# A Mamba layer with a feed-forward block: scan in one piece, output projection step by step

### Which function is being tuned?

```python
xz = einsum('bld,ed->ble', x, W_in); xc, z = split(xz, 2)
xc = silu(causal_depthwise_conv(xc, conv_w) + conv_b)
xp = einsum('bld,ed->ble', xc, W_x)            # B_in (16), C (16), dt (1)
delta = softplus(xp[..., -1:] * w_dt + b_dt)
dA  = exp(delta[..., None] * A)                # A = -exp(A_log), [2048, 16]
dBx = (delta * xc)[..., None] * B_in[:, :, None, :]
h = dA_t * h + dBx_t;  y_t = sum_n h * C_t     # scan over 2048 positions
y = (y + D_param * xc) * silu(z)
x1 = layernorm(x + einsum('ble,de->bld', y, W_out))
x2 = layernorm(x1 + ffn(x1))                   # second stage, unchanged
```

### What does the change do?

The dA and dbx buffers go from four of 8 states to two of 16 states, and each operation on a half becomes one on the whole. The output projection waits for each step's ybuf columns in place of the whole loop. On ScalarE the statistics of the previous chunk come after the first dA, the transposes are evacuated in steps 2 to 5, the projection in steps 6 to 12, and xp in step 13. GpSimd computes the first half of vv ahead of the store and the cast.

```diff
@@ -348,10 +348,10 @@
     crep = [tsb(f"crep{j}", [P, NST * T], BF16) for j in range(2)]
     dtrep = [tsb(f"dtrep{j}", [P, T], F32) for j in range(2)]
     delta = [tsb(f"delta{j}", [P, T], F32) for j in range(8)]
-    dA = [tsb(f"dA{j}", [P, 8 * T], FP16) for j in range(4)]
-    dbx = [tsb(f"dbx{j}", [P, 8 * T], BF16) for j in range(4)]
+    dA = [tsb(f"dA{j}", [P, NST * T], FP16) for j in range(2)]
+    dbx = [tsb(f"dbx{j}", [P, NST * T], BF16) for j in range(2)]
     hc = tsb("hc", [P, NST * T], BF16)
-    fixb = [tsb(f"fixb{j}", [P, 8], F32) for j in range(2)]
+    fixb = tsb("fixb", [P, NST], F32)
     scar = tsb("scar", [P, NDT * NST], F32)
     gtmp = tsb("gtmp", [P, T], F32)
     ybuf = [tsb(f"ybuf{j}", [P, NDT * T], BF16) for j in range(2)]
@@ -366,24 +366,24 @@
     def it_bk(i):
         return i // NCH, i % NCH
 
-    def emit_wout(t, i):
+    def emit_wout_kt(t, i, kt):
         par = i % 2
-        ev.wait(t, f"dloop_{i}")
-        if i > 0:
+        ev.wait(t, f"ydt_{i}_{kt}")
+        if kt == 0 and i > 0:
             for grp in range(4):
                 ev.wait(t, f"woev_{i - 1}_{grp}")
-        for kt in range(NDT):
-            jj = i * NDT + kt
-            ev.wait(t, f"wold_{jj}")
-            for grp in range(4):
-                tM, nh = grp // 2, grp % 2
-                jx = t.matmul(ps_wo[grp][:],
-                              ybuf[par][:, kt * T + tM * P:kt * T + (tM + 1) * P],
-                              wout_ring[jj % 2][:, nh * 512:(nh + 1) * 512],
-                              start=(kt == 0), stop=(kt == NDT - 1))
-            ev.inc(jx, "pe", 1)
-            ev.mark(f"woK_{jj}", "pe")
-        ev.mark(f"wo_{i}", "pe")
+        jj = i * NDT + kt
+        ev.wait(t, f"wold_{jj}")
+        for grp in range(4):
+            tM, nh = grp // 2, grp % 2
+            jx = t.matmul(ps_wo[grp][:],
+                          ybuf[par][:, kt * T + tM * P:kt * T + (tM + 1) * P],
+                          wout_ring[jj % 2][:, nh * 512:(nh + 1) * 512],
+                          start=(kt == 0), stop=(kt == NDT - 1))
+        ev.inc(jx, "pe", 1)
+        ev.mark(f"woK_{jj}", "pe")
+        if kt == NDT - 1:
+            ev.mark(f"wo_{i}", "pe")
 
     def emit_ln1_evac(v, i):
         par = i % 2
@@ -531,11 +531,7 @@
                                 in_=bc_scr[par][2 * NST:2 * NST + 1].broadcast_to([P, T]))
                 ev.inc(j, "gr", 16)
                 ev.mark(f"rep_{i}", "gr")
-                if i > 0:
-                    emit_y1st(g, i - 1)
-                if i + 1 < n_iters:
-                    emit_xcast(g, i + 1)
-                for h in range(2):
+                def vhalf(h):
                     ev.wait(g, f"deltaH_{i}_{h}")
                     ev.wait(g, f"siluxc_{i}_{h * 8 + 7}")
                     if i >= 2 and h == 0:
@@ -547,6 +543,12 @@
                     j = g.drain()
                     ev.inc(j, "gc", 1)
                     ev.mark(f"vH_{i}_{h}", "gc")
+                vhalf(0)
+                if i > 0:
+                    emit_y1st(g, i - 1)
+                if i + 1 < n_iters:
+                    emit_xcast(g, i + 1)
+                vhalf(1)
             if n_iters > 0:
                 emit_y1st(g, n_iters - 1)
             g.wait_ge(ev.sem("gy0"), ev.cnt["gy0"])
@@ -613,9 +615,11 @@
                 ev.inc(jx, "pe", 1)
                 ev.mark(f"xp_{i}", "pe")
                 if i > 0:
-                    emit_wout(t, i - 1)
+                    for kt in range(NDT):
+                        emit_wout_kt(t, i - 1, kt)
             if n_iters > 0:
-                emit_wout(t, n_iters - 1)
+                for kt in range(NDT):
+                    emit_wout_kt(t, n_iters - 1, kt)
 
         @blk.scalar
         def _(s):
@@ -696,18 +700,16 @@
                 ev.mark(f"deltaH_{i}_{h}", "ac")
 
             def emit_dA(i, dt):
-                for nh in range(2):
-                    jh = (i * NDT + dt) * 2 + nh
-                    da_t = dA[jh % 4]
-                    if jh >= 4:
-                        ev.wait(s, f"scan_{jh - 4}")
-                    for n8 in range(8):
-                        n = nh * 8 + n8
-                        jx = s.activation(da_t[:, n8 * T:(n8 + 1) * T], delta[dt % 8][:],
-                                          AF.Exp,
-                                          scale=a_sb[:, dt * NST + n:dt * NST + n + 1])
-                    jx = ev.inc(jx, "ac", 1)
-                    ev.mark(f"dA_{jh}", "ac")
+                jd = i * NDT + dt
+                da_t = dA[jd % 2]
+                if jd >= 2:
+                    ev.wait(s, f"scan_{jd - 2}")
+                for n in range(NST):
+                    jx = s.activation(da_t[:, n * T:(n + 1) * T], delta[dt % 8][:],
+                                      AF.Exp,
+                                      scale=a_sb[:, dt * NST + n:dt * NST + n + 1])
+                jx = ev.inc(jx, "ac", 1)
+                ev.mark(f"dA_{jd}", "ac")
 
             if n_iters > 0:
                 prep_tails(0)
@@ -720,24 +722,24 @@
 
             for i in range(n_iters):
                 nxt = i + 1 if i + 1 < n_iters else None
-                if i > 0:
-                    emit_lnstat(s, i - 1)
                 for dt in range(NDT):
                     if dt == 8:
                         prep_delta_half(i, 1)
                     emit_dA(i, dt)
+                    if dt == 0 and i > 0:
+                        emit_lnstat(s, i - 1)
                     if nxt is not None:
                         if dt == 0:
                             prep_tails(nxt)
-                        if dt < 4:
-                            for j2 in range(4 * dt, 4 * dt + 4):
+                        if 2 <= dt < 6:
+                            for j2 in range(4 * (dt - 2), 4 * (dt - 2) + 4):
                                 prep_trev(nxt, j2)
-                        elif dt <= 10:
+                        elif 6 <= dt <= 12:
                             sched = [5, 5, 5, 5, 4, 4, 4]
-                            m0 = sum(sched[:dt - 4])
-                            for mm in range(m0, m0 + sched[dt - 4]):
+                            m0 = sum(sched[:dt - 6])
+                            for mm in range(m0, m0 + sched[dt - 6]):
                                 prep_evac(nxt, mm)
-                        if dt == 12:
+                        if dt == 13:
                             prep_xpev(nxt)
                 if nxt is not None:
                     prep_delta_half(nxt, 0)
@@ -757,53 +759,39 @@
                     if dt % 8 == 0:
                         ev.wait(v, f"vH_{i}_{dt // 8}")
                         ev.wait(v, f"zsil_{i}_{dt // 8 * 8 + 7}")
-                    jh0 = (i * NDT + dt) * 2
-                    ev.wait(v, f"dA_{jh0}")
-                    ev.wait(v, f"dA_{jh0 + 1}")
-                    for nh in range(2):
+                    jd = i * NDT + dt
+                    ev.wait(v, f"dA_{jd}")
+                    jx = v.tensor_tensor(
+                        dbx[jd % 2][:].rearrange("p (n t) -> p n t", n=NST),
+                        vv[par][:, dt * T:(dt + 1) * T].unsqueeze(1)
+                        .broadcast_to([P, NST, T]),
+                        brep[par][:].rearrange("p (n t) -> p n t", n=NST),
+                        OP.mult)
+                    v.drain()
+                    if k > 0:
                         jx = v.tensor_tensor(
-                            dbx[(jh0 + nh) % 4][:].rearrange("p (n t) -> p n t", n=8),
-                            vv[par][:, dt * T:(dt + 1) * T].unsqueeze(1)
-                            .broadcast_to([P, 8, T]),
-                            brep[par][:, nh * 8 * T:(nh + 1) * 8 * T]
-                            .rearrange("p (n t) -> p n t", n=8),
+                            fixb[:],
+                            dA[jd % 2][:].rearrange("p (n t) -> p n t", n=NST)[:, :, 0],
+                            scar[:, dt * NST:(dt + 1) * NST],
                             OP.mult)
-                    v.drain()
-                    if k > 0:
-                        for nh in range(2):
-                            jx = v.tensor_tensor(
-                                fixb[nh][:],
-                                dA[(jh0 + nh) % 4][:].rearrange("p (n t) -> p n t", n=8)[:, :, 0],
-                                scar[:, dt * NST + nh * 8:dt * NST + nh * 8 + 8],
-                                OP.mult)
                         v.drain()
-                        for nh in range(2):
-                            jx = v.tensor_tensor(
-                                dbx[(jh0 + nh) % 4][:].rearrange("p (n t) -> p n t", n=8)[:, :, 0],
-                                dbx[(jh0 + nh) % 4][:].rearrange("p (n t) -> p n t", n=8)[:, :, 0],
-                                fixb[nh][:], OP.add)
-                    for nh in range(2):
-                        jx = v.memset(dA[(jh0 + nh) % 4][:]
```

(42 more changed lines are left out.)

### What does the profiler show before the change?

How to read it: one execution, slowest core, us unless ns; L and a number is a source line. 1 busy time by engine, 2 the same in 40 slices (tenths; PEclk the granted TensorE clock), 3 DMA queues, 4 the chain that set the end, 5 groups by cost and what they waited for, 6 DMA issues and landing times.

```text
span 8459.8 us, 67583 instructions; the slowest of 8 cores (8350.0 to 8459.8 us)
## 1 busy us (share of the span) xinstructions
PE 3701.7 (44%) x18720; PEld 1917.6 (23%) x18720; DVE 4774.8 (56%) x5289; ACT 3235.3 (38%) x8279; POOL 359.8 (4%) x514
## 2 busy tenths in 40 slices
PE   4446414234251432515234251432410178787888
PEld 2223303123030321303123130312300022222222
DVE  1000779797786979779797787979779400000000
ACT  4442445353353534435353453534443122211222
POOL 0000000000000000000000000000000000000000
PEclk9999757667565666656566565656755588888988
DMA  3575313123131322323123131322310333232332
GB/s 83 114 128 155 110 52 103 58 78 111 52 97 43 103 78 60 110 55 100 53 86 105 46 110 43 103 67 68 112 46 0 75 95 95 90 90 78 104 100 92
DMA packets 591436, 707.97 MB, mean 84 GB/s; under 512 B 421359, under 2 KB 421359, under 8 KB 552160
## 3 DMA queue, kind: packets, MB, share of 16 engines
q1 hardware_dynamic: 561024, 608.48, 23.7%
q0 software_dynamic: 30048, 95.17, 6.3%
HBM read 707.33 MB, written 71.84 MB: 92 GB/s over the span
## 4 chain that ended last, share of the span: by engine, by line
DVE 24%; PE 22%; DVEq 15%; DMA 14%; ACT 8%; issue 5%; POOLq 1%; another core or an unknown queue 1%; ACTq 0%; POOL 0%; SPq 0%
DVE hc L790 10%; DVEq L795 9%; PE ps_h L982 6%; PE ps_xz L584 6%; DMA w1s_r<-win1s_scr 4%; DMA wout_r<-woutT_scr 4%; DMA w_r<-w2T_scr 3%; PE ps_oB L1014 3%; ACT dA L706 3%; DVE dbx L764 3%; PE ps_wo L380 3%; DVE hc L808 2%; DVE hc L803 2%; DVEq L771 2%; DVEq L807 2%
## 5 line engine op out<-in xcount | busy, mean ns | idle before, releaser
L790 DVE TENSOR_TENSOR_SCAN hc<-dA,dbx 128x2048 bf16<-128x2048 f16 x512 | 2238.5, 4414 | 20.6 <-issue 2.3
L706 ACT ACTIVATE dA<-delta,a_sb 128x256 f16<-128x256 f32 x4096 | 1678.2, 495 | 1075.4 <-DVE hc L790 1071.8
L380 PE MATMUL ps_wo<-wout_r,ybuf 128*128 128x512 bf16 x1024 | 361.4, 497 | 2285.4 <-DVE ybuf L820 2091.2
L584 PE MATMUL ps_xz<-xT,w1s_r 128*128 128x256 bf16 x8192 | 1103.4, 301 | 282.3 <-ACT xc L659 134.0
L764 DVE TENSOR_TENSOR dbx<-vv,brep 128x2048 bf16<-128x2048 bf16 x512 | 604.5, 1222 | 902.5 <-ACT dA L706 683.7
L584 PEld LDWEIGHTS ps_xz<-xT,w1s_r 128*128 128x128 bf16 x8192 | 857.6, 107 | 497.5 <-issue 314.6
L380 PEld LDWEIGHTS ps_wo<-wout_r,ybuf 128*128 128x128 bf16 x1024 | 100.3, 113 | 2541.1 <-issue 2510.7
L600 PE MATMUL ps_xz<-xT,win_r 128*128 128x256 bf16 x2048 | 406.9, 375 | 532.2 <-ACT zsil L667 343.0
L803 DVE TENSOR_TENSOR hc<-hc,crep 128x2048 bf16<-128x2048 bf16 x512 | 608.2, 1230 | 20.1 <-issue 1.5
L1014 PE MATMUL ps_oB<-w_r,h_sb 128*128 128x512 bf16 x2048 | 516.9, 398 | 89.7 <-DMA w_r<-w2T_scr 74.9
L982 PE MATMUL ps_h<-y1T,w1t_sb 128*128 128x512 bf16 x2048 | 513.8, 396 | 11.7 <-DVE su_sb L1100 11.0
(11 more groups left out here) (114 smaller groups left out, 3771.4 us busy)
## 6 DMA issues: line engine op xcount, KB each, us to landing
w1s_r<-win1s_scr SPq DMA_DIRECT2D x256, 1024.0 KB, 5.2
w_r<-w2T_scr SPq DMA_DIRECT2D x512, 256.0 KB, 3.1
win_r<-winT_scr SPq DMA_DIRECT2D x256, 256.0 KB, 2.9
wout_r<-woutT_scr SPq DMA_DIRECT2D x256, 256.0 KB, 2.6
win1s_scr<-p_stage SPq DMA_DIRECT2D x64, 256.0 KB, 2.4
brep<-bc_scr POOLq DMA_DIRECT2D x16, 1024.0 KB, 7.7
crep<-bc_scr POOLq DMA_DIRECT2D x16, 1024.0 KB, 11.7
out<-outsb SPq DMA_DIRECT2D x32, 512.0 KB, 3.4
```

Source lines behind the costliest of these rows:

```text
L380: jx = t.matmul(ps_wo[grp][:], ybuf[par][:, kt * T + tM * P:kt * T + (tM + 1) * P], wout_ring[jj % 2][:, nh * 512:(nh + 1) * 512], start=( ...
L584: jx = t.matmul(pst[:], w1s_ring[jj % 2][:, (k4 * NKD + kt) * P:(k4 * NKD + kt + 1) * P], xT[par][:, kt * TE + 1 + k4:kt * TE + 1 + k4 + T ...
L706: jx = s.activation(da_t[:, n8 * T:(n8 + 1) * T], delta[dt % 8][:], AF.Exp, scale=a_sb[:, dt * NST + n:dt * NST + n + 1])
L790: jx = v.tensor_tensor_scan(hc[:, nh * 8 * T:(nh + 1) * 8 * T], dA[(jh0 + nh) % 4][:], dbx[(jh0 + nh) % 4][:], 0.0, OP.mult, OP.add)
```

### How fast was the old version?

| what | before |
|---|---|
| median of 2 runs | 8497.8 us (8484.59 to 8511.02) |
| the profiled execution | 8462.54 us |
| its span on the slowest core, core 7 | 8459.8 us |
| span of the cores | 8350.0 to 8459.8 us |
| VectorE busy | 4774.8 us (56%) |
| TensorE busy | 3701.7 us (44%) |
| ScalarE busy | 3235.3 us (38%) |
| GpSimd busy | 359.8 us (4%) |
| mean granted clock, core 7 | 0.708 of full speed |

### What happened to the run time?

Run time went down by 8.1%.

The changed kernel takes 7767.68 us (median of 11 runs, 7739.32 to 7821.99) against 8458.93 us of the kernel before in the same comparison (10 runs, 8438.04 to 8511.02). The ratio is 0.9188, with a 95% interval of 0.9159 to 0.9216.

What follows compares the result with a forecast made beforehand. The prediction took VectorE to set the pace in the first stage. From 8498 us it took 680 for boundaries and 65 for joined halves, and added 120 for new stalls: near 7870 us, range 7760 to 8020.

Steps and rivals of the forecast that it cites:

- the start: Time of the kernel before from which the forecast subtracted its gains: 8498 us.
- The main cause: Boundary between chunks: output projection groups start with their own steps, so most of VectorE's 35.7 us wait there goes.
- The room for it: TensorE before the steps end: about 81 us left after the input projection, against 35 us for 16 projection groups.
- The second term: Boundary between chunks: GpSimd's products, 11.0 us, leave the path because their inputs are ready before it.
- The boundary: VectorE's gap between chunks: 57.8 us falls to 14 us, gaining 43 us each, 680 us in all.
- The term for joined halves: VectorE's steps: seven fewer small instructions save 0.2 to 0.3 us per step, some 65 us over 256 steps.
- The charge for new stalls: First stage: ScalarE has less lead from later evacuations and whole-scan dA waits; 8 us per iteration, about 120 us.

### Why was the prediction right?

**The forecast was 7870 us, with 7760 to 8020 as its range; 7767.68 us is inside it, at its lower edge.** It forecast a gain of 628 us from 8498 us, and 691 us were measured. Of the 102 us between the forecast and the measured time, 39 us are the start: over more runs the kernel before took 8458.93 us.

**The main cause was named rightly: the output projection leaves the boundary between chunks.** Before, its 64 matmuls began when all 16 steps of a chunk were done, and VectorE waited about 35.7 us for them, 568.1 us over the kernel. After, each group of four begins with its own step, and VectorE waits 2.3 us, 35.8 us in all. With only this wait set back to the end of the loop, the kernel took 8333.37 us, ratio 0.9798 against 0.9188. With only this part put into the kernel before, it took 7948.75 us, ratio 0.9369: a gain of 6.3% (about 536 us) out of a whole of 8.1%, or 78%.

**The room for it was read rightly.** The prediction argued that the input projection, moved two steps later, would still end about 81 us before the steps do, with 35 us of projection to catch up. In the trace after it ends at 2396.8, and the steps at 2477.9: 81 us. TensorE waits for steps 14 and 15. Its waits for weights in the first stage grew from 166.3 us to 290.2 us, with one of 10.4 us; at this boundary they cost nothing, since it catches up all the same.

**The second term was right: GpSimd's products leave the boundary too.** About 11 us stood there for vv = delta * xc, which the first step needs. After, it is ready. The boundary was forecast at 14 us and measures 13.6 us; the sum for all boundaries was forecast at 680 us, and VectorE's waits for the projection and for the products fell by 532.3 + 141.9 = 674 us. Two moves were needed for the smaller part. With the first half of vv late again the kernel took 7966.74 us, about 139 us more. With the statistics ahead of the first dA again, dA for step 0 is made after them and VectorE waits 4.84 us at the boundary: 7805.27 us, about 61 us more by ratios whose intervals overlap; the first stage, from its first step to its last, was 67 us longer (median of 8 cores). The prediction counted that wait as gone without naming the move that removes it.

**The term for joined halves was too small.** It said 0.2 to 0.3 us per step, 65 us in all. A step between undisturbed neighbours went from 18.89 us (2708.11 to 2727.00) to 18.47 us (2682.46 to 2700.93), 0.42 us for seven instructions, 107 us over 256 steps. That is 60 ns for an instruction less. The Trainium skill ("Perfetto Trace Analysis", section "Optimizing Scalar/DVE Operations") gives about 60 ns of data-access overhead per VectorE instruction on SBUF; the steps agree. The gain in operations is small because the scan's cost goes by elements: two of 128x2048 took 8.74 us and one of 128x4096 takes 8.69 us.

**The charge for new stalls was mis-sized, and half its reason was wrong.** The prediction charged 8 us per iteration, 120 us, to two causes: the evacuations now around the second delta half, and dA that waits for a whole scan. The waits for dA grew by 68.3 us, and 89.8 us of the 102.1 us after (without the kernel's first wait) stand in front of one step of each chunk, step 9. It comes just behind the second delta half. But the evacuations lay around that half before, too: in steps 4 to 10, against 6 to 12 now, and the second delta half comes ahead of the dA of step 8. With the evacuations two steps earlier again the waits for dA were 94.5 us, at other steps, and the ratio of 0.9183 did not move; the first stage was 26 us shorter (median of 8 cores). So the move costs some 26 us, by one execution of each kernel, but it does not make the waits for dA. Joining the halves does: with halves of dA, dbx and the operations back, these waits fell to 25.9 us, below the 34.8 us of the kernel before.

The timelines of one chunk show how. With halves ScalarE refills the first buffer during the second half of the scan and has only 3.3 us of dA left when the scan ends; with whole buffers it has 6.5 us, and enters the evacuations later. This is the step in the timeline of the kernel after, first ScalarE and then VectorE (start us, busy us, operation, count, idle before it):

```profile
2657.40 6.49 ACT L708 ACTIVATE dA<-delta,a_sb 128x256 f16<-128x256 f32 x16
```

```profile
2663.98 2.29 DVE L764 TENSOR_TENSOR dbx<-vv,brep 128x4096 bf16<-128x4096 bf16 x1 [3.74 <-ACT dA L708]
```

Count from the end of the scan of step 4, which releases the last dA ahead of the evacuations. With whole buffers the dA of step 9 is ready after 86.8 us, and VectorE wants it after 83.2 us. With halves it is ready after 84.4 us and wanted after 85.4 us. So of the 4.7 us between a wait and none, some 2.5 us are ScalarE's later refill, and 2.2 us are VectorE, which comes earlier because its steps are shorter; no run separates the two. By VectorE's rows, joining the halves gained about 138 us (108.7 busy, 29.1 in short gaps) and gave 93 us back (74.8 of waits for dA, 18.6 for the second half of vv). With the halves back the kernel took 7897.34 us, about 97 us more by the ratio, but its first stage was only 47 us longer (median of 8 cores). The rows fit the latter; the difference stays open.

**A price was missed: vv beside VectorE.** The prediction took GpSimd's products off the path for nothing. They now run in a step of VectorE, which takes 20.87 us (2438.35 to 2459.22) in place of 18.47 us; with vv back at the boundary VectorE's busy time was 38.4 us lower. That is most of the reason why busy time fell by only 53.8 us, where joining the halves is worth 108.7 us of it.

**What makes the sum come out.** -680 became -674, -65 became -107, +120 became +68, and +38 was missing: -675 us in place of -625 us. That the total is only 50 us off is in part luck: two terms were too cautious, by 42 and 52 us, and the missing price and the boundary took 44 us of that back. The spans of the two profiled cores differ by 660 us, and by about 685 us without the 24 us by which the waits in the feed-forward stage were longer on the second one, so some 10 us stay without a term.

### What carries over to other kernels?

When an engine waits at the end of a loop for a consumer that only accumulates over the steps, look at how long that consumer's engine had been idle: if it is longer than the consumer's work, a mark per step takes all but the last part of it off the path, here 119 us of idle time against 35 us of work, and 35.7 us down to 2.3 us per chunk. What stood beside the long wait then ends last, so look at each row behind it (here the products on GpSimd, then the first dA) and move those in the same change. Joining two half buffers into one saved a fixed cost per instruction here, but it also took away the early refill; read the lead of the engine that fills them before counting on the first alone.

### What did the runs show of the hardware that was not expected?

GpSimd and VectorE slow each other, and not evenly. The timeline of the kernel after, in the step in which vv is computed and, from 2694.49 on, in a quiet one (start us, busy us, engine, line, operation, count, idle before it):

```profile
2441.35 8.69 DVE L785 TENSOR_TENSOR_SCAN hc<-dA,dbx 128x4096 bf16<-128x4096 f16 x1
...
2445.47 13.31 POOL L540 TENSOR_TENSOR vv<-delta,xc 128x256 bf16<-128x256 f32 x8 [36.76 <-ACT delta L697]
...
2450.61 2.67 DVE L794 TENSOR_TENSOR hc<-hc,crep 128x4096 bf16<-128x4096 bf16 x1
...
2454.97 1.00 DVE L798 TENSOR_TENSOR hc<-hc 128x1024 bf16<-128x1024 bf16 x1
...
2456.85 0.60 DVE L802 TENSOR_TENSOR hc<-hc 128x256 bf16<-128x256 bf16 x1
...
2694.49 2.29 DVE L794 TENSOR_TENSOR hc<-hc,crep 128x4096 bf16<-128x4096 bf16 x1
...
2698.15 0.69 DVE L798 TENSOR_TENSOR hc<-hc 128x1024 bf16<-128x1024 bf16 x1
...
2699.42 0.29 DVE L802 TENSOR_TENSOR hc<-hc 128x256 bf16<-128x256 bf16 x1
```

The scan that was under way kept its 8.69 us, and GpSimd's first product, begun in its middle, ended only when it did, after 4.7 us (GpSimd is busy for 4.73 us of 2445.4 to 2450.2 with this one instruction). From then on both are longer, as if they took turns: the other seven products take 1.2 us each in place of the 0.66 us of one alone, and each of VectorE's operations 0.22 to 0.38 us more than in the quiet step, whatever its size. By these rows a small operation loses the larger share: 0.60 us in place of 0.29 us against 2.67 us in place of 2.29 us. In the kernel before, at the boundary, the same eight products took 5.04 us with VectorE idle; here they took 13.31 us.

The Trainium skill ("SBUF — State Buffer", section "Who interferes with whom") says that a VectorE instruction with two SBUF inputs contends with a GpSimd instruction that reads SBUF, and that the contention on the shared ports is an exclusive lock. The scan agrees with that: the product beside it took 4.7 us in place of 0.66 us. VectorE's later operations lost less each than a whole product of 0.66 us.
